# A two-layer graph kernel: the first layer's row sum made by accumulating products with the identity, and second-layer node chunks given places of their own among the late edge steps

**Trace summary.** The page is one execution under the profiler, slowest core; times in us unless marked ns, Lnnn a source line. Parts: engine busy times, 40 slices in busy tenths (PEclk is TensorE's granted clock), DMA queues, the critical chain, the costliest instruction groups (busy, mean ns, idle before and its releaser), DMA issues.

```text
span 1450.1 us, 23233 instructions
## 1 busy us (share of the span) xinstructions
PE 1001.2 (69%) x5382; PEld 756.2 (52%) x5382; DVE 1206.5 (83%) x3332; ACT 945.0 (65%) x2445; POOL 834.2 (58%) x653
## 2 busy tenths in 40 slices
PE   3667678878888872013333328889999999999652
PEld 2445456666666752002222216667777787787431
DVE  3899999999999994989999944467998888888765
ACT  9777777787777771028888833345556666555676
POOL 5877777777767600015544447888888777661221
PEclk9898999998899996555555559999999999999875
DMA  4433344444454403755565654446655666663332
GB/s 99 109 100 94 95 117 124 125 122 129 122 150 145 145 27 119 212 138 127 150 152 151 151 128 110 121 120 162 160 161 161 167 176 176 181 176 107 96 108 84
DMA packets 265481, 191.92 MB, mean 132 GB/s; under 512 B 43744, under 2 KB 251739, under 8 KB 265339
## 3 DMA queue, kind: packets, MB, share of 16 engines
q1 hardware_dynamic: 226939, 159.08, 40.4%
q0 software_dynamic: 38400, 31.28, 9.0%
HBM read 158.85 MB, written 30.90 MB: 131 GB/s over the span
## 4 chain that ended last, share of the span: by engine, by line
DVE 21%; PE 16%; POOL 8%; issue 7%; ACT 6%; DMA 5%; SPq 1%; DVEq 1%; ACTq 0%; POOLq 0%
POOL arena L576 7%; PE psum L799 4%; PE psum L667 4%; DMA arena<-rel_scratch 3%; DVE arena L1235 3%; DVE arena L1269 3%; DVE arena L1263 3%; ACT arena L1020 2%; DVE node_table L1211 2%; DVE arena L1325 2%; ACT arena L998 1%; PE psum L809 1%; DVE arena L1244 1%; PE psum L807 1%; PE psum L781 1%
## 5 line engine op out<-in xcount | busy, mean ns | idle before, releaser
L576 POOL DMA_INDIRECT arena<-in_x,idx_all x240 | 358.9, 1496 | 143.9 <-issue 75.5
L576 POOL DMA_INDIRECT arena<-x_scratch,idx_all x240 | 297.1, 1238 | 89.8 <-issue 79.1
L667 PE MATMUL psum<-arena 128*128 128x125 f32 x1776 | 221.4, 278 | 0.4 <-DMA arena<-x_scratch 0.4
L759 PE MATMUL psum<-ident,arena 128*120 128x128 f32 x250 | 66.1, 430 | 215.0 <-POOL arena L612 215.0
L667 PEld LDWEIGHTS psum<-arena 128*128 128x128 f32 x1776 | 211.1, 194 | 0.9 <-issue 0.8
L725 PE MATMUL psum<-arena 125*128 125x128 f32 (+2 forms) x532 | 134.6, 407 | 107.6 <-ACT arena L860 107.6
L612 POOL TENSOR_TENSOR arena<-arena 128x600 f32<-128x600 f32 x50 | 72.5, 1450 | 234.6 <-ACT arena L949 234.6
L759 PEld LDWEIGHTS psum<-ident,arena 128*120 128x120 f32 x250 | 45.8, 213 | 236.0 <-POOL arena L612 214.1
L725 PEld LDWEIGHTS psum<-arena 125*128 125x128 f32 x532 | 94.5, 218 | 130.9 <-ACT arena L860 118.7
L621 POOL TENSOR_TENSOR arena<-arena,be_row 125x512 f32<-125x512 f32 x60 | 76.3, 1272 | 124.9 <-DVE arena L1331 124.5
L1128 DVE TENSOR_SCALAR arena<-arena,win_f 128x500 f32<-128x500 f16 x222 | 105.8, 515 | 46.4 <-DMA arena<-rel_scratch 41.4
(11 more groups left out here) (129 smaller groups left out, 2535.2 us busy)
## 6 DMA issues: line engine op xcount, KB each, us to landing
arena<-rel_scratch SPq DMA_DIRECT2D x120, 125.0 KB, 3.6
arena<-in_node_vec SPq DMA_DIRECT2D x50, 300.0 KB, 3.5
arena<-in_x SPq DMA_DIRECT2D x50, 300.0 KB, 4.0
x_scratch<-arena SPq DMA_DIRECT2D x50, 300.0 KB, 3.2
arena<-x_scratch SPq DMA_DIRECT2D x60, 250.0 KB
out<-arena SPq DMA_DIRECT2D x60, 250.0 KB
arena<-in_x SPq DMA_DIRECT2D x100, 128.0 KB
arena<-x_scratch SPq DMA_DIRECT2D x100, 128.0 KB
```

The source lines that it names most:

```text
L576: pool.indirect_dma_start(out=rows[u][0:ROWS, t, :], out_offset=None, in_=table, in_offset=bass.IndirectOffsetOnAxis(ap=idx_all[0:ROWS, k, ...
L667: mm = pe.matmul(banks[1][:, t * ROWS:(t + 1) * ROWS], L["windows"][v][:, (t * B + w) * D:(t * B + w + 1) * D], L["onehots"][v][:, at:at + ...
L759: mm = pe.transpose(psum[0:NPART, at:at + D], relu_c[u][:, j * NPART:(j + 1) * NPART], ident[:, :])
```

**Old kernel.**

- time, median of three runs: 1450.78 us (1449.79 to 1453.87)
- profiled execution: 1452.0 us, span 1450.1 us
- VectorE busy: 1206.5 us, 83% of the span
- TensorE busy: 1001.2 us, 69%
- ScalarE busy: 945.0 us, 65%
- GpSimd busy: 834.2 us, 58%
- GpSimd sum of the ELU parts (L612): 50 times, mean 1450 ns
- ScalarE normalized rows of the first layer (L963): two per chunk, mean 482 ns

**Reference program.**

```python
z = x @ W_fc.T
e = z[src] * z[dst]
alpha = segment_softmax(e, dst)
hout = segment_sum(alpha * z[src], dst) * node_vec1
hout = (hout - mean(hout, 0)) * rsqrt(var(hout, 0) + 1e-5) * gamma0 + beta0
x = layernorm(x + elu(hout))
h = relu(concat(x[src], x[dst]) @ W1 + b1)
w = sigmoid(h @ W2 + b2)
att = x + segment_sum(w * x[src], dst)
y = layernorm(att) * gamma1 + beta1
out = layernorm(x + y)
```

**Patch.** ScalarE's two parts of ELU are no longer added on GpSimd. TensorE multiplies each of them with the identity and accumulates both products in PSUM; the column clearing stays on GpSimd. Of the five rows of a chunk VectorE now normalizes four and ScalarE one. In the second edge pass the schedule is a list of places, each with an edge step, a node chunk, or both. When several node chunks come free at the same edge step, the further ones get places without an edge step right behind it. Chunks 55 to 59 stay behind the last edge step, and wait for all sums. The schedule of the other (wide) path keeps its order. The calls that only take the new names are left out.

```diff
-ACT_NORM_FROM = 3
+ACT_NORM_FROM = 4
...
-def node_steps(chunks):
-    at, steps = -1, {}
-    for c in range(chunks):
-        at = max(at + 1, released(c, chunks) + DRAIN - 1)
-        steps[at] = c
-    return steps
-def att_places(chunks, nodes):
-    place, before = {}, {}
-    last = {}
-    for s in sorted(nodes):
-        c = nodes[s]
-        place[c] = ATT_BANK + c % 2 if s < chunks + DRAIN else c % 8
-        before[c] = last.get(place[c], -1)
-        last[place[c]] = c
+def plan_inside(chunks):
+    plan, c = [], 0
+    for step in range(chunks + DRAIN - 1):
+        plan.append([step, None])
+        while c < chunks and released(c, chunks) + DRAIN - 1 <= step:
+            if plan[-1][1] is not None:
+                plan.append([None, None])
+            plan[-1][1] = c
+            c += 1
+    return plan + [[None, c] for c in range(c, chunks)]
+def plan_behind(chunks):
+    return [[None, None]] * LOAD_AHEAD + [[None, c] for c in range(chunks)]
+def last_edge_step(plan):
+    return max((p for p, (step, _) in enumerate(plan) if step is not None), default=-1)
+def att_places(plan):
+    place, before, last = {}, {}, {}
+    for p, (_, c) in enumerate(plan):
+        if c is not None:
+            place[c] = ATT_BANK + c % 2 if p <= last_edge_step(plan) else c % 8
+            before[c] = last.get(place[c], -1)
+            last[place[c]] = c
     return place, before
-def interleaved(chunks, nodes, *stages):
-    for s in range(0, max(nodes) + STORE_LAG + 1):
+def interleaved(chunks, plan, *stages):
+    for p in range(len(plan) + STORE_LAG):
         for of, lag, fn in stages:
-            k = s - lag if of == "edge" else nodes.get(s - lag, -1)
+            if of == "edge":
+                step = plan[p][0] if p < len(plan) else None
+                k = -1 if step is None else step - lag
+            else:
+                k = plan[p - lag][1] if 0 <= p - lag < len(plan) else None
+                k = -1 if k is None else k
             if 0 <= k < chunks:
                 fn(k, k % ESLOTS, k // ESLOTS)
...
-    NODES_NARROW, NODES_WIDE = node_steps(EC), {EC + DRAIN + c: c for c in range(EC)}
+    INSIDE, BEHIND_ALL = plan_inside(EC), plan_behind(EC)
+    TAIL = [c for _, c in INSIDE[last_edge_step(INSIDE) + 1:]]
...
-            def add_exp(c, u, i):
-                pool.wait_ge(exp_ready, c + 1)
-                pool.tensor_tensor(relu_c[u], relu_c[u], exp_c[u], ALU.add).then_inc(elu_ready, 1)
+            def clear_cols(c, u, i):
+                pool.wait_ge(elu_ready, c + 1)
                 pool.memset(node_cols(c), 0.0).then_inc(cols_zeroed, 1)
-            straight(NCH, NSLOTS, (0, add_exp))
+            straight(NCH, NSLOTS, (0, clear_cols))
...
-                    mm = pe.transpose(psum[0:NPART, at:at + D], relu_c[u][:, j * NPART:(j + 1) * NPART], ident[:, :])
+                    pe.matmul(psum[0:NPART, at:at + D], relu_c[u][:, j * NPART:(j + 1) * NPART], ident[:, :], start=True, stop=False)
+                    mm = pe.matmul(psum[0:NPART, at:at + D], exp_c[u][:, j * NPART:(j + 1) * NPART], ident[:, :], start=False, stop=True)
...
             def attend_narrow(c, u, i):
-                pe.wait_ge(added, TPC * released(c, EC))
-                attend(*att_places(EC, NODES_NARROW), c, u, i)
+                pe.wait_ge(added, TPC * (EC if c in TAIL else released(c, EC)))
+                attend(*att_places(INSIDE), c, u, i)
...
-                    interleaved(EC, NODES_NARROW, ("edge", 2, hidden_rows), ("edge", 1, turn_rows(L1, rows1)),
+                    interleaved(EC, INSIDE, ("edge", 2, hidden_rows), ("edge", 1, turn_rows(L1, rows1)),
...
-                act.activation(exp_c[u], exp_c[u], ACT.Exp, scale=-1.0).then_inc(exp_ready, 1)
+                act.activation(exp_c[u], exp_c[u], ACT.Exp, scale=-1.0).then_inc(elu_ready, 1)
```

More of the change, by code:

```diff
@@ L392, in gnn_two_layers @@
         bn_step, bn_log, bn_root = sem("bn_step"), sem("bn_log"), sem("bn_root")
-        neg_ready, exp_ready, elu_ready, elu_turned, s_ready = (
-            sem(s) for s in ("neg_ready", "exp_ready", "elu_ready", "elu_turned", "s_ready"))
+        neg_ready, elu_ready, elu_turned, s_ready = (sem(s) for s in ("neg_ready", "elu_ready", "elu_turned", "s_ready"))
         norm_dve, norm_act = sem("norm_dve"), sem("norm_act")
@@ L521, in l1_loads @@
                 if narrow:
-                    interleaved(EC, NODES_NARROW, ("edge", 0, map_load(L1)), ("node", -LOAD_AHEAD, x1_load), ("node", STORE_LAG, out_store))
+                    interleaved(EC, INSIDE, ("edge", 0, map_load(L1)), ("node", -LOAD_AHEAD, x1_load), ("node", STORE_LAG, out_store))
                 else:
@@ L525, in l1_loads @@
                     wide_sums(L1, agg_dram, 1)
-                    interleaved(EC, NODES_WIDE, ("node", -LOAD_AHEAD, x1_load), ("node", STORE_LAG, out_store))
+                    interleaved(EC, BEHIND_ALL, ("node", -LOAD_AHEAD, x1_load), ("node", STORE_LAG, out_store))
             by_width(sp, l1_loads)
@@ L628, in l1_pool @@
                 if narrow:
-                    interleaved(EC, NODES_NARROW, ("edge", 0, gather1), ("node", 0, add_beta))
+                    interleaved(EC, INSIDE, ("edge", 0, gather1), ("node", 0, add_beta))
                 else:
@@ L632, in l1_pool @@
                     pool.wait_ge(wide_kept, 2 * NCH)
-                    interleaved(EC, NODES_WIDE, ("node", 0, add_beta))
+                    interleaved(EC, BEHIND_ALL, ("node", 0, add_beta))
             by_width(pool, l1_pool)
@@ L812, in attend_narrow @@
             def attend_narrow(c, u, i):
-                pe.wait_ge(added, TPC * released(c, EC))
-                attend(*att_places(EC, NODES_NARROW), c, u, i)
+                pe.wait_ge(added, TPC * (EC if c in TAIL else released(c, EC)))
+                attend(*att_places(INSIDE), c, u, i)
             def attend_wide(c, u, i):
-                attend(*att_places(EC, NODES_WIDE), c, u, i)
+                attend(*att_places(BEHIND_ALL), c, u, i)
             def l1_pe(narrow):
                 if narrow:
-                    interleaved(EC, NODES_NARROW, ("edge", 2, hidden_rows), ("edge", 1, turn_rows(L1, rows1)),
+                    interleaved(EC, INSIDE, ("edge", 2, hidden_rows), ("edge", 1, turn_rows(L1, rows1)),
                                 ("edge", 1, expand(L1)), ("node", 0, attend_narrow), ("edge", 2, logit_rows), ("edge", 3, sum_rows))
@@ L823, in l1_pe @@
                     wide_turn(L1, 1)
-                    interleaved(EC, NODES_WIDE, ("node", 0, attend_wide))
+                    interleaved(EC, BEHIND_ALL, ("node", 0, attend_wide))
             pe.wait_ge(center_ready, 1)
@@ L986, in sigmoid_rows, with squares @@
                 act.activation(gate1[0:ROWS, u, :], banks[2][0:ROWS, CHUNK:CHUNK + TPC], ACT.Exp, bias=nb2_col[0:ROWS, :], scale=-1.0).then_inc(L1["weight"], 1)
-            def squares(nodes):
-                place, _ = att_places(EC, nodes)
+            def squares(plan):
+                place, _ = att_places(plan)
                 return lambda c, u, i: square_rows(banks[place[c]], c, u, i)
@@ L1023, in l1_act @@
                 if narrow:
-                    interleaved(EC, NODES_NARROW, ("edge", 2, relu_rows), ("node", 2, inverse_b), ("edge", 1, copy_in(L1, xsT1, xdT1, L1["product"], True)),
-                                ("edge", 2, sigmoid_rows), ("node", 2, norm_out), ("node", 0, squares(NODES_NARROW)), ("node", 0, inverse_a))
+                    interleaved(EC, INSIDE, ("edge", 2, relu_rows), ("node", 2, inverse_b), ("edge", 1, copy_in(L1, xsT1, xdT1, L1["product"], True)),
+                                ("edge", 2, sigmoid_rows), ("node", 2, norm_out), ("node", 0, squares(INSIDE)), ("node", 0, inverse_a))
                 else:
@@ L1031, in l1_act @@
                                                                  engine=mybir.EngineType.Activation))
-                    interleaved(EC, NODES_WIDE, ("node", 2, inverse_b), ("node", 2, norm_out), ("node", 0, squares(NODES_WIDE)), ("node", 0, inverse_a))
+                    interleaved(EC, BEHIND_ALL, ("node", 2, inverse_b), ("node", 2, norm_out), ("node", 0, squares(BEHIND_ALL)), ("node", 0, inverse_a))
             for u in range(NSLOTS):
@@ L1316, in add_sums, with scale_gamma @@
                     dve.tensor_tensor(into, psum[:, at:at + n], into, ALU.add).then_inc(added, 1)
-            def scale_gamma(nodes):
-                place, _ = att_places(EC, nodes)
+            def scale_gamma(plan):
+                place, _ = att_places(plan)
                 return lambda c, u, i: scale_rows(banks[place[c]], c, u, i)
@@ L1348, in l1_dve @@
                     dve.wait_ge(cols_zeroed, NCH)
-                    interleaved(EC, NODES_NARROW, ("edge", 4, add_sums), ("edge", 0, make_onehot(L1)), ("node", 1, scale_gamma(NODES_NARROW)), ("node", 2, shift_b),
```

(3 more changed lines are left out.)

**Effect.** The kernel now needs 2.7% less time.

The kernel took 1412.17 us (median of four executions, 1411.58 to 1412.62) where the kernel before took 1450.49 us; the ratio is 0.9728, with a 95% interval of 0.9712 to 0.9744. That is 38.3 us faster. The forecast was 1415 us.

The account below looks back on a forecast made before the run. The prediction took VectorE to bound the first layer's normalization and a full TensorE, with VectorE 86% busy, the late edge steps; 1450.8 - 12 (normalization) - 24 (schedule) gave about 1415 us, range 1398 to 1436.

Parts of the forecast that it names:

- the first layer's part: First layer's normalization: without GpSimd's sum and with a fourth row, VectorE gains 0.2 to 0.3 us a chunk, 12 us in all.
- the schedule: Second edge pass: 12 chunks move among late edge steps, 60 us go away behind it, 36 are added, leaving 24 us.
- the first term: First layer's normalization: most of 0.75 us hold-up goes, a fourth row costs 0.28; 0.2 to 0.3 us a chunk, 12 us.
- The fourth row: First layer's normalization: VectorE takes one more row, 0.28 us a chunk; ScalarE then needs about 3.0 us, not setting the pace.
- The step on TensorE: First layer's normalization: TensorE needs ten products, about 2.6 us a chunk, and does not set the pace.
- strongest case on the slow side: Doubled products stay at low clock, 4.5 us a chunk, 25 us more; moved chunks save nothing: 1475 us; slower 0.04.
- the price of a moved chunk: Late edge steps of the second edge pass: each of 12 moved node chunks costs 3 us, 36 in all.

**Why the prediction was right, and where its terms missed.**

The forecast, 1415 us, was 3 us from the 1412.17 us measured, inside the range of 1398 to 1436. Both directions were right. That the sum came so close was luck, for its two terms missed in opposite directions: the first layer's part was put at 12 us and gave 25 to 30, the schedule was put at 24 us and gave 8.6. One error was 13 to 18 us, the other 15, and they cancelled.

**The main cause of the gain is that GpSimd's sum no longer holds up VectorE in the first layer's normalization.** VectorE sets the pace there (38.4 of 40 us busy before). While GpSimd summed for 1.45 us, two of VectorE's operations between buffers in SBUF waited for it: a tiny one on 5 values per partition, which makes the shifts of a chunk's rows, took 616 ns in the mean before and 132 ns after, a normalized row 558 and 344 ns. A chunk took 3.94 us before and 3.43 after. With an idle sum of the same size put back into the changed kernel, one that no instruction waits for, a chunk took 4.13 us and the kernel 1450.55 us, 38 us more: the 30 us that this part of the change had gained and, on top, the cost of VectorE's fourth row, 9.5 us when it was moved by itself in the kernel before. Of the 38 us, 34.4 lie in the normalization. That excludes the other two readings as sources of the gain by themselves, a shorter chain from ScalarE to TensorE and TensorE's higher clock: in that run both were as in the changed kernel, with no GpSimd result between ScalarE and TensorE and the clock at 0.96 to 1.00. The Trainium skill, page "SBUF — State Buffer", section "Who interferes with whom", states that a VectorE instruction with two SBUF inputs contends with a GpSimd instruction that reads SBUF, and that one in a 2-port mode contends with GpSimd. The traces agree in the lines they show: the tiny operation reads two SBUF tiles and was never above 159 ns beside the column clearing, which only writes; the operation that reads PSUM kept its 0.81 to 0.82 us with and without the sum. A row, which reads one SBUF tile, was slowed by both: 1.22 to 1.49 us beside the sum, 0.68 us beside the clearing and 0.33 us beside neither, in the kernel before. Which mode a row runs in no trace here shows.

**The size of the first term was wrong.** The prediction took most of the 0.75 us between three rows beside and not beside the sum, took off 0.28 us for the fourth row, and then went down to 0.2 to 0.3 us a chunk with no row behind that discount; it said of the other short operations only that they should gain a little. That little was the largest single piece: 0.62 to 0.13 us busy a chunk for the tiny operation, 0.49 us, where three rows gained 3 x 0.14 = 0.42 us. The prediction took a chunk whose rows took 0.84 us for one that the sum had left alone. But in 18 of 35 chunks the sum held up the tiny operation shortly ahead of the rows, and in the other 17 one of the rows, so that every chunk paid. The measured term, with the fourth row in it, is 0.51 us a chunk, 25.1 us. With the first layer's part undone and only the schedule left the kernel took 1442.24 us, so that part is worth 30 us as a difference of times.

**The fourth row was a cost, as forecast, but not needed.** The prediction charged VectorE 0.28 us for it and expected ScalarE to stay below the limit at 3.0 us. ScalarE took 3.06 (35.55 us for 11.6 chunks). In the kernel before, moving the row alone made it 9.5 us slower. In the changed kernel, giving it back made a chunk 3.33 us and the kernel 1408.3 us, with ScalarE at 39.62 of 40 us busy. So the two engines lie close together there, and the fourth row costs the changed kernel about 4 us. The row given back did not save its full 0.28 us: ScalarE was full, and VectorE's three rows met GpSimd's column clearing more often (426 ns in the mean against 344). How much either of these cost was not separated.

**The step on TensorE was wrong and did no harm.** The prediction priced a product with the identity like a transpose, 0.26 us at the lower clock, and so ten at 2.6 us a chunk. Measured were 28.22 us for 11.6 chunks, 2.4 each, but by another way. The trace shows a 128 x 128 product of float32 as two matrix instructions and a transpose as one: 20 instructions a chunk, from 700.47 to 702.91 us, 0.24 us a product at the upper clock. At the lower clock ten of them would need about twice that, an estimated 4.9 us, more than VectorE's 3.43. The clock rose instead, to 0.93 in the stretch of 640 to 680 us and to 0.99 and 1.00 after it, where the kernel before held 0.50 with TensorE busy for 13.2 of 40 us with transposes alone. The prediction's strongest case on the slow side, products that stay at the low clock, therefore would have set the pace by this estimate, and did not happen; the near hit on 2.6 us is luck, double the instructions at double the clock. The Trainium skill, page "TensorE: Matmul & The Clock Gate", section "Part 4: PE-mode transpose", states, of bf16 transposes, that the full clock does not engage for them; the trace agrees, for float32, with 0.50 beside transposes and 1.00 beside products, though the busy share rose as well, and no run here separates the two.

**The schedule: the mechanism held, the price of a moved chunk was too low.** The prediction said that 12 chunks move from behind the pass, where each costs 5.0 us, to the late edge steps, where each costs 3. Behind the pass 56.8 us went, 4.7 each; in the pass 46.7 us came, 3.9 each (4.3 in the trace of the kernel with the schedule alone). By itself the schedule brings 8.6 us, not 24. Part of what the price left out is read from the trace: TensorE was working without a gap in those steps, 10.0 us long, and a chunk needs 1.75 us of it (from 1270.79 to 1272.53 us in the trace before), while the prediction said that TensorE was full there and yet put only VectorE's 2.9 and ScalarE's 3.5 us beside the price; it also took a step for 8.8 us, the mean from 1150 to 1300 us. What makes up the remaining 2 us is open. Leaving four products of each moved chunk out (1412.89 us), leaving three quarters of ScalarE's rows of them out (1415.2 us), loading the edge targets earlier (1414.31 us) and loading a chunk's x rows later, so that SyncE's wait for the load fell from 52.0 to 16.6 us (1408.22 us, ratio 0.9722 where the changed kernel has 0.9728) shortened the late steps by 2.3 us at most. The last of these may have gained some us in earlier steps; its executions spread from 1403.17 to 1410.96 us. The two changes of the loads changed which wait came last, and the late steps stayed as long. In a step with two chunks, 13.5 to 14.1 us long, VectorE is busy for 11.7 to 12.4 us and TensorE for 12.9 to 14.1, of which an estimated 10.0 + 1.75 = 11.75 us is its work. So several engines are near their limit together; that this is why no single edit helps is argued, not shown. Less work for VectorE in those chunks and both changes of the loads together were not tried.

**What to carry to other kernels.**

When an engine sets the pace, look at the mean against the shortest time of each of its small operations: a 5-value operation with a mean of 616 ns and a minimum of 128 is waiting for another engine, and most of that wait comes back when the other's work goes: here VectorE's two operations got 0.63 us a chunk shorter, with a fourth row in it, and the chunk 0.51 us. Look at all operations that can meet the other engine, for a wait that leaves one of them may move to the next. To prove it, put the suspected work back where nobody waits for its result. And a node of work moved from a slack stretch into a full one must be priced with every engine that is full there, and then with the waits of the queues that issue its loads.

**What the runs showed of the hardware.**

- An idle GpSimd sum of 128 x 600 values per chunk cost 38 us over 50 chunks, though no instruction used its result. A VectorE operation that runs 0.13 us alone took 1.00 us and ended with the sum.
- VectorE's aggregation of the statistics of a row took 156 ns in the mean in the run with the idle sum beside them and 156 ns in the changed kernel, which has no sum.
- A normalized row of 120 x 128 values took 0.33 us alone, 0.68 us beside GpSimd's clearing of 128 x 600 values and 1.22 to 1.49 us beside its sum of as many, in the kernel before.
- A float32 product with the identity costs two matrix instructions where the transpose costs one; TensorE's clock went from 0.50 to 1.00 when ten products replaced five transposes a chunk.
